# Masked keys and queries of the attention loop placed by transfers into zeroed tiles, with the weight packs loaded piece by piece inside the loop

### What is the reference?

```python
x_norm = _layer_norm(x, ln_gamma, ln_beta)
qkv = x_norm @ w_qkv.T + b_qkv                       # 16 heads of 8
scores = jnp.einsum('bhqd,bhkd->bhqk', q, k) * scale
attn = jax.nn.softmax(scores, axis=-1)
out = jnp.einsum('bhqk,bhkd->bhqd', attn, v)
...
x = x + _L0_attn_ref(_layernorm(x), ...)
x = x + _L0_xattn_ref(_layernorm(x), ctx_1024, ctx_1024, ...)
x = x + _L0_ffn_ref(_layernorm(x), ...)
x = x + _L1_attn_ref(_layernorm(x), ...)
x = x + _L1_xattn_ref(_layernorm(x), ctx_1024, ctx_1024, ...)
x = x + _L1_ffn_ref(_layernorm(x), ...)
```

### Which lines change?

The masked copies are no longer computed. The columns of the query and key weights are permuted on the host (`spread`), so that head h of a slice has partitions h, h+4, h+8, ... in place of 8 adjoining ones. SyncE then copies every fourth partition of kT and qT into the tile of its head by a transfer within SBUF, four transfers of 32 rows of 1 KB for the keys of an item and four for its queries. The other rows stay zero: GpSimd sets kx's second buffer and both buffers of qx to zero ahead of everything that it does for the loop. GpSimd's two products per item go away. The weight packs, 17 pieces, are issued by SyncE in the loop, two pieces per item in the order F, B, context, C, D, E, one behind the keys and one behind the queries, and no longer each after the landing of the one before. Some signals of a later stage share a semaphore.

```diff
-        t = sems("pipe", "xT qk_ps qk kx qx v_ps v nat rowmax parts max_ps maxT tsc exp pv recip heads headsT_ps headsT out_ps "
+        t = sems("pipe", "xT qk_ps qk v_ps v nat rowmax parts max_ps maxT tsc exp pv recip heads headsT_ps headsT out_ps "
                          "res plusbias")
+        keys_landed = [Signal(ctx.enter_context(nc.semaphore(f"pipe_keys_landed_{n}"))) for n in range(2)]
+        queries_landed = [Signal(ctx.enter_context(nc.semaphore(f"pipe_queries_landed_{n}"))) for n in range(2)]
         STEPS = range(-3, ITEMS + 2)
+        LOAD_ORDER = [(pack, n) for pack in ("F", "B", "context", "C", "D", "E") for n in range(PIECES[pack][1])]
...
-                wait(pe, t.kx, i + 1)
+                landed(pe, keys_landed, i)
...
-                wait(pe, t.qx, m + 1)
+                landed(pe, queries_landed, m)
...
-        def pipe_key_mask(pool, k):
-
-            wait(pool, t.qk, 2 * k + 1)
-            wait(pool, t.kx, k)
-            wait(pool, t.nat, 2 * (k - 1))
-            nc.gpsimd.tensor_tensor(kx2[:, k % 2, :, :], bc(kT4[:, k % 4, :], 1, HG), bc(w("headmask"), 2, TOK), ALU.mult).then_inc(t.kx.sem, 1)
+        def rows_of_head(h):
+
+            return slice(h, P, HG)
+
+        def landed(eng, signals, k):
+
+            eng.wait_ge(signals[k % 2].sem, signals[k % 2].at(16 * HG * (k // 2 + 1)))
+
+        def pipe_keys_spread(sp, k):
+
+            wait(sp, t.qk, 2 * k + 1)
+            wait(sp, t.nat, 2 * (k - 1))
+            for h in range(HG):
+                sp.dma_start(kx2[rows_of_head(h), k % 2, h, :], kT4[rows_of_head(h), k % 4, :]).then_inc(keys_landed[k % 2].sem, 16)
 
         def first_key_mask(dve):
 
             wait(dve, t.qk, 1)
-            nc.vector.tensor_tensor(kx2[:, 0, :, :], bc(kT4[:, 0, :], 1, HG), bc(w("headmask"), 2, TOK), ALU.mult).then_inc(t.kx.sem, 1)
-
-        def pipe_query_mask(pool, k):
-
-            wait(pool, t.qk, 2 * k + 2)
-            wait(pool, t.tsc, 2 * (k - 1))
-            nc.gpsimd.tensor_tensor(qx2[:, k % 2, :, :], bc(qT4[:, k % 4, :], 1, HG), bc(w("headmask"), 2, TOK), ALU.mult).then_inc(t.qx.sem, 1)
+            nc.vector.tensor_tensor(kx2[:, 0, :, :], bc(kT4[:, 0, :], 1, HG), bc(w("headmask"), 2, TOK), ALU.mult).then_inc(keys_landed[0].sem, 16 * HG)
+
+        def pipe_queries_spread(sp, k):
+
+            wait(sp, t.qk, 2 * k + 2)
+            wait(sp, t.tsc, 2 * (k - 1))
+            for h in range(HG):
+                sp.dma_start(qx2[rows_of_head(h), k % 2, h, :], qT4[rows_of_head(h), k % 4, :]).then_inc(queries_landed[k % 2].sem, 16)
+
+        def pipe_sp(sp, i):
+
+            if there(i + 1) and i + 1 > 0:
+                pipe_keys_spread(sp, i + 1)
+            if i >= 0:
+                load_piece(sp, 2 * i)
+            if there(i):
+                pipe_queries_spread(sp, i)
+            if i >= 0:
+                load_piece(sp, 2 * i + 1)
+
+        def load_piece(sp, m):
+
+            if m < len(LOAD_ORDER):
+                pack, n = LOAD_ORDER[m]
+                to, source, done = (context, ctx_in, load.context) if pack == "context" else (wt[pack], packs_in[pack], loads[pack])
+                piece = pieces_of(pack)[n]
+                sp.dma_start(to[:, piece], source[:, piece]).then_inc(done.sem, 16)
...
-            if there(i + 1) and i + 1 > 0:
-                pipe_key_mask(pool, i + 1)
-            if there(i):
-                pipe_query_mask(pool, i)
...
-            for p in ("B", "context", "F", "C", "D", "E"):
-                there_, source, landed = (context, ctx_in, load.context) if p == "context" else (wt[p], packs_in[p], loads[p])
-                for n, piece in enumerate(pieces_of(p)):
-                    sp.dma_start(there_[:, piece], source[:, piece]).then_inc(landed.sem, 16)
-                    sp.wait_ge(landed.sem, landed.at(16 * (n + 1)))
+            sp.wait_ge(init.blank.sem, init.blank.at(SPREADS_SET))
+            for i in STEPS:
+                pipe_sp(sp, i)
...
+            nc.gpsimd.memset(kx2[:, 1, :, :], 0.0).then_inc(init.blank.sem, 1)
+            nc.gpsimd.memset(qx2[:], 0.0).then_inc(init.blank.sem, 1)
...
+    spread = 32 * (r // 32) + DH * (r % HG) + r % 32 // HG
...
-        "headmask": (r[:, None] % 32 // DH == np.arange(HG)[None, :]).astype(f),
+        "headmask": (r[:, None] % HG == np.arange(HG)[None, :]).astype(f),
...
-        "A_wq": qkv[0:D].T, "A_wk": qkv[D:2 * D].T, "A_wv": qkv[2 * D:].T,
-        "A_bq": col(bqkv[0:D]), "A_bk": col(bqkv[D:2 * D]), "A_bv": over(bqkv[2 * D:]),
+        "A_wq": qkv[0:D][spread].T, "A_wk": qkv[D:2 * D][spread].T, "A_wv": qkv[2 * D:].T,
+        "A_bq": col(bqkv[0:D][spread]), "A_bk": col(bqkv[D:2 * D][spread]), "A_bv": over(bqkv[2 * D:]),
```

More of the change, by code:

```diff
@@ L39 @@
 ROUND = 1.5 * 2.0 ** 23
-ONES_SET, ROUND_SET, POWERS_SET, MAXES_SET = 1, 3, 5, 6
+ONES_SET, ROUND_SET, POWERS_SET, MAXES_SET, SPREADS_SET = 1, 3, 5, 6, 8
 PACKS = {
@@ L744, in dve_context @@
             dve.wait_ge(e.k.sem, e.k.at(1))
[L745 to L748, removed]
+            nc.vector.tensor_reduce(ksum[:], kT[:].rearrange("p (b m) -> p b m", m=S), AX.X, ALU.add).then_inc(e.keyside.sem, 1)
+            nc.vector.tensor_scalar(querybias[:], w("groupmask"), w("E_bq"), None, ALU.mult).then_inc(e.keyside.sem, 1)
+            dve.wait_ge(e.keyside.sem, e.keyside.at(KEYS_SUMMED))
+            nc.vector.tensor_tensor(ksb[:], bc(ksum[:], 2, H), bc(w("E_headblk"), 1, PB), ALU.mult).then_inc(e.keyside.sem, 1)
             dve_first_layer(dve)
         def pe_means(pe):
-            pe.wait_ge(e.ksb.sem, e.ksb.at(1))
+            pe.wait_ge(e.keyside.sem, e.keyside.at(SUMS_BY_HEAD))
             pe.wait_ge(e.q.sem, e.q.at(1))
@@ L1317, in tempered_act @@
             nc.scalar.activation(xT, psK[:, 0:TOK], ACT.Copy).then_inc(E1.s.xT.sem, 1)
-            act.wait_ge(e.querybias.sem, e.querybias.at(1))
+            act.wait_ge(e.keyside.sem, e.keyside.at(QUERYBIAS_DONE))
             act.wait_ge(e.q_ps.sem, e.q_ps.at(1))
@@ L2058, in build @@
             "s": signals(f"shift:{G - 1} shift_1:1 exp:{G} nans:2 pT:2 pT_odd:2 " + weighing), "tbank": (psT[0], psS[0], psS[1], psQ)})
-        e = sems("E", "k_ps v_ps k kx v querybias ksum ksb q_ps q mean_ps mean sq halves z z2 kept var h_ps h logt_ps "
+        e = sems("E", "k_ps v_ps k kx v keyside q_ps q mean_ps mean sq halves z z2 kept var h_ps h logt_ps "
                       "clipped over_t v_var layer")
+        KEYS_SUMMED, QUERYBIAS_DONE, SUMS_BY_HEAD = 1, 2, 3
         d = sems("D", "maps_ps inplace biasprod bias_ps biasT biases")
@@ L2216, in layouts @@
     c.update({
-        "B_wq": np.asarray(i["L0_xattn_w_q"]).T, "B_wk": grouped(i["L0_xattn_w_k"]).T, "B_wv": grouped(i["L0_xattn_w_v"]).T,
-        "B_bq": col(i["L0_xattn_b_q"]), "B_bk": col(grouped(i["L0_xattn_b_k"])), "B_bv": col(grouped(i["L0_xattn_b_v"])),
+        "B_wq": np.asarray(i["L0_xattn_w_q"])[spread].T, "B_wk": grouped(i["L0_xattn_w_k"])[spread].T, "B_wv": grouped(i["L0_xattn_w_v"]).T,
+        "B_bq": col(np.asarray(i["L0_xattn_b_q"])[spread]), "B_bk": col(grouped(i["L0_xattn_b_k"])[spread]), "B_bv": col(grouped(i["L0_xattn_b_v"])),
         "B_wo": np.asarray(i["L0_xattn_w_o"]).T, "B_bo": over(i["L0_xattn_b_o"]),
@@ L2257, in layouts @@
     c.update({
-        "E_wq": i["L1_xattn_Wq"].T, "E_wk": i["L1_xattn_Wk"].T, "E_wv": even_odd(i["L1_xattn_Wv"].T),
-        "E_bq": col(i["L1_xattn_bq"]), "E_bk": col(i["L1_xattn_bk"]), "E_bv": over(even_odd(i["L1_xattn_bv"])),
+        "E_wq": i["L1_xattn_Wq"][spread].T, "E_wk": i["L1_xattn_Wk"][spread].T, "E_wv": even_odd(i["L1_xattn_Wv"].T),
+        "E_bq": col(i["L1_xattn_bq"][spread]), "E_bk": col(i["L1_xattn_bk"][spread]), "E_bv": over(even_odd(i["L1_xattn_bv"])),
         "E_wo": i["L1_xattn_Wo"].T, "E_bo": over(i["L1_xattn_bo"]),
@@ L2263, in layouts @@
         "E_w3": blocks(np.repeat(i["L1_xattn_w3"].T, S, axis=1)), "E_b3": over(np.repeat(i["L1_xattn_b3"], 2 * H)),
-        "E_headblk": (r[:, None] // DH == np.arange(H)[None, :]).astype(f), "E_featscale": featscale.reshape(P, 6),
+        "E_headblk": (HG * (r[:, None] // 32) + r[:, None] % HG == np.arange(H)[None, :]).astype(f), "E_featscale": featscale.reshape(P, 6),
         "F_w1": i["L1_ffn_w1"].T, "F_cw": over(i["L1_ffn_conv_w"][:, 0, :].T), "F_cb": over(i["L1_ffn_conv_b"]),
```

### What did one profiled run look like?

One profiled execution on the slowest core, in us unless ns is written; L12 is line 12 of the kernel. 1 busy time (PEld: TensorE's weight loads), 2 busy tenths in 40 slices (PEclk: granted clock), 3 DMA queues, 4 the chain that ended last, 5 costly groups with the idle time before them and its releaser, 6 DMA issues.

```text
span 230.1 us, 7997 instructions; the slowest of 8 cores (227.0 to 230.1 us)
## 1 busy us (share of the span) xinstructions
PE 214.9 (93%) x3320; PEld 161.8 (70%) x3320; DVE 149.0 (65%) x415; ACT 132.1 (57%) x257; POOL 121.5 (53%) x169
## 2 busy tenths in 40 slices
PE   8799999999999999999999999999999898888893
PEld 5467767778777767787867668787777665666552
DVE  4254767779878767875776464885567229664543
ACT  2643567777766678765754546574477137570232
POOL 7378898888888987977624011243620076220100
PEclk9999999999999999999999997999999999999998
DMA  5343544545540000000000000000000000000000
GB/s 99 142 148 94 180 122 132 158 106 160 166 123 3 4 3 0 7 3 3 0 3 6 3 3 0 3 0 3 0 3 3 3 0 0 3 0 3 0 0 23
DMA packets 3347, 9.84 MB, mean 43 GB/s; under 512 B 368, under 2 KB 880, under 8 KB 3312
## 3 DMA queue, kind: packets, MB, share of 16 engines
q1 hardware_dynamic: 3312, 9.34, 14.1%
HBM read 9.21 MB, written 0.13 MB: 41 GB/s over the span
## 4 chain that ended last, share of the span: by engine, by line
PE 43%; POOL 17%; issue 14%; DVE 11%; ACT 10%; DMA 4%; POOLq 0%; SPq 0%; ACTq 0%; DVEq 0%
PE psO L1818 5%; POOL kx L2012 5%; POOL qx L2023 4%; POOL in_rstd L1516 3%; PE psT L1763 3%; PE psS L1754 3%; PE psS L1122 2%; DMA w_A<-weights_A 2%; PE psK L333 2%; DMA x<-x_tiles 2%; ACT kT L1944 2%; PE psQ L1884 2%; PE psO L439 2%; PE psV L1846 2%; PE psS L593 2%
## 5 line engine op out<-in xcount | busy, mean ns | idle before, releaser
L1578 DVE TENSOR_REDUCE maxes<-psS 128x16 f32<-128x1024 f32 x32 | 39.0, 1219 | 17.6 <-PE psS L1754 17.6
L1754 PE MATMUL psS<-kx,qT 32*64 32x256 f32 x512 | 35.4, 388 | 0.0
L2012 POOL TENSOR_TENSOR kx<-kT,w_A 128x1024 f32<-128x1024 f32 x15 | 28.4, 1893 | 12.0 <-ACT kT L1944 12.0
L1763 PE MATMUL psT<-qx,kT 32*64 32x256 f32 x512 | 33.6, 375 | 0.0
L2023 POOL TENSOR_TENSOR qx<-qT,w_A 128x1024 f32<-128x1024 f32 x16 | 30.3, 1893 | 2.4 <-PE psT L1763 2.4
L1531 ACT ACTIVATE xn<-x,in_shift,in_rstd 128x128 f32<-128x128 f32 x32 | 14.0, 485 | 17.4 <-POOL in_shift L1524 13.4
L1952 ACT ACTIVATE shifted<-psT 128x1024 f32<-128x1024 f32 x16 | 16.3, 1022 | 11.6 <-PE psT L1763 11.5
L1952 ACT ACTIVATE probs<-psT 128x1024 f32<-128x1024 f32 x16 | 16.4, 1022 | 10.1 <-PE psT L1763 10.0
L1763 PEld LDWEIGHTS psT<-qx,kT 32*64 32x64 f32 x512 | 20.1, 131 | 2.9
L333 PE MATMUL psK<-ones 128*128 128x256 bf16 x138 | 18.1, 273 | 2.7 <-DVE esums L793 1.7
L1754 PEld LDWEIGHTS psS<-kx,qT 32*64 32x64 f32 x512 | 16.2, 131 | 6.2 <-issue 3.3
(11 more groups left out here) (343 smaller groups left out, 473.7 us busy)
## 6 DMA issues: line engine op xcount, KB each, us to landing
w_D<-weights_D SPq DMA_DIRECT2D x4, 477.5 KB, 3.4
w_F<-weights_F SPq DMA_DIRECT2D x3, 512.0 KB, 3.5
context<-ctx_T SPq DMA_DIRECT2D x2, 512.0 KB, 4.3
w_D<-weights_D SPq DMA_DIRECT2D x2, 477.0 KB, 3.4
w_C<-weights_C SPq DMA_DIRECT2D x2, 418.5 KB, 3.4
x<-x_tiles SPq DMA_DIRECT2D x1, 768.0 KB, 4.8
w_C<-weights_C SPq DMA_DIRECT2D x1, 419.0 KB, 3.6
w_A<-weights_A SPq DMA_DIRECT2D x1, 329.0 KB, 5.0
```

The costliest lines, as they stand in the source:

```text
L1578: nc.vector.tensor_reduce(maxes[:, k % 2, 2 * half:2 * half + 2, 0:2 * HG], psSS[:, :].rearrange("p (g r m) -> p g r m", g=2, m=S), AX.X, ...
L1754: last = nc.tensor.matmul(psS[g % 2][o:o + 64, (b // 2) * 256:(b // 2) * 256 + 256], qT4[rows_of(g), k % 4, batch(b)], kx2[rows_of(g), k % ...
L1763: last = nc.tensor.matmul(psT[g % 2][64 * e:64 * e + 64, n * 256:n * 256 + 256], kT4[rows_of(g), k % 4, batch(b)], qx2[rows_of(g), k % 2, ...
L2012: nc.gpsimd.tensor_tensor(kx2[:, k % 2, :, :], bc(kT4[:, k % 4, :], 1, HG), bc(w("headmask"), 2, TOK), ALU.mult).then_inc(t.kx.sem, 1)
```

### What were the times without the change?

| | |
|---|---|
| median of 3 runs | 234.92 us (232.97 to 239.54) |
| profiled execution, its own time | 231.87 us |
| its span, slowest core (core 3) | 230.1 us |
| spans of the 8 cores | 227.0 to 230.1 us |
| PE busy | 214.9 us (93%) |
| DVE busy | 149.0 us (65%) |
| ACT busy | 132.1 us (57%) |
| POOL busy | 121.5 us (53%) |

### Did it help?

Change in run time: +3.4%.

The changed kernel took 241.70 us (median of 4 runs, 240.28 to 242.33) beside 233.94 us (232.58 to 239.54) of the kernel before in the same series: a ratio of 1.0343 with a 95% interval of 1.0249 to 1.0438, so 3.4% slower. The prediction said 236.0 us, 232.0 to 240.5, with no change beyond 2% as the likeliest case. It missed. In some executions single cores run at a lower granted clock and the whole takes some per cent longer, whatever the kernel; the ratios here leave those executions out.

What follows compares the result with a forecast made beforehand. The prediction took TensorE to bound the loop: 234.9 us before, - 0.4 for GpSimd's work removed, + 1.5 for zeroing at the start, mask transfers costing nothing, = 236.0 us, range 232.0 to 240.5.

Steps and rivals of the forecast that it cites:

- the one on the masks: Loop, masks moved to the DMA queue: keys and queries should land 1 to 2 us before TensorE asks.
- TensorE bounds the loop, and 3.8 us of GpSimd per step are off its path: Self-attention loop: TensorE sets the 6.58 us step; removing about 3.8 us of GpSimd returns 0.05 us per step, some 0.4 in all.
- The 17% that the chain of waits gave to GpSimd: Loop: GpSimd's share of the chain of waits, read as a recurrence beside TensorE at almost the same period.
- The rival: Loop: GpSimd's recurrence sets the 6.58 us step; 0.8 us less in eight steps, ending at 230.0 us; faster by over 2%: 0.10.
- Zeroing two tiles first delays the start by 2.4 us, of which 1.5 are left: Start: about 2.9 us of zeroing makes ScalarE's first normalisation 2.4 us later; 1.5 us counted at the first full step.
- some 6 us: Loop: keys are ready about a step before use, so mask transfers have this much room for latency.
- How long a landing takes: Loop, DMA queue: a piece of a pack lands in 3.4 us, with four small transfers behind it.
- The slow side: Loop: masks landing 1 us late behind pieces in eight steps give 244 us; slower by over 2%: 0.16.

### Why was the prediction wrong?

The step that failed is the one on the masks: "keys and queries should still land 1 to 2 us before TensorE asks". In the trace of the changed kernel TensorE waited on each of the eight cores, at step 3 or step 7, 0.75 to 2.1 us for the last query transfer, and the granted clock went to half speed with it (0.50 over 8 us on one core, with TensorE busy). The step with the wait took 10.7 to 12.9 us on seven of the cores, 9.7 on the eighth, where 6.5 to 6.9 is clean. This is the main cause of the measured 3.4%: at the end of the loop the median core is 8.6 us behind the kernel before (134.9 beside 126.3 us), of which 1.5 to 2 us is the start and about 7 us are these waits and the slow clock with them (on average per core 2.1 us of waits over 0.55 us and 3.9 us of clock, the rest shorter waits).

Point by point:

- **TensorE bounds the loop, and 3.8 us of GpSimd per step are off its path: right.** Clean steps took 6.6 us before and 6.5 after; 3.8 us less work of GpSimd per step bought under 0.1 us. The 17% that the chain of waits gave to GpSimd were not there to be had. The rival, in which GpSimd sets the step and the kernel gets faster, is out.
- **Zeroing two tiles first delays the start by 2.4 us, of which 1.5 are left: right in kind, a little low.** Step 0 ended at 22.4 instead of 19.6 us. With the shortest time that any core showed for each step, the changed loop would end at 127.8 us, 1.5 behind the kernel before as measured and 2.1 behind the same sum for it. The prediction had only the serial work; between 6 and 16 us the granted clock was also 0.66 to 0.83 on all cores after the change, where it was 1.00 before, and with the zeroing moved away it was 1.00 on seven of the eight. But taking this delay away saved nothing in the total: with the zeroing moved into an idle stretch, step 0 ended 2.5 us earlier and the kernel took 241.59 us (ratio 1.042 beside 1.034 without that move, the intervals overlap), since TensorE then met the late masks earlier.
- **Keys and queries have "some 6 us" of room for the latency of their transfers: wrong.** It left out what issuing costs. One transfer of 32 rows holds SyncE 0.59 us (plain loads had held it 0.33 to 0.42 us before), and a step has ten: 5.9 us of 6.5 at best. SyncE works in order, so an item's queries leave behind the next item's keys and a piece. On one core they left at 33.9 to 36.3 us and were asked for at 39.3, 3.6 us after the last one was issued, and landed at 41.0.
- **How long a landing takes: wrong.** The prediction took it from a piece alone (3.4 us). Behind a piece the four query transfers of 32 KB landed in 5.0 us at the median, without a piece in 1.8.
- **What a late mask costs: wrong in kind.** The slow side was put as 1 us late in each of eight steps, 244 us. In fact there were one to three waits over 0.55 us per core, and those with the slow clock cost two to seven times their length: 2.1 us of waiting and 4.2 us lost on core 2, 1.7 and 6.8 us on core 6, 1.3 and 9.7 us on core 0. Waits for keys of 0.7 to 1.3 us brought no slow clock. The cores differ in this, and the slowest of eight sets the time.

What the runs isolate: it takes both, the eight mask transfers and the pieces beside them. The totals alone do not tell these kernels apart, as the intervals of their ratios overlap; the traces do, each of one execution on eight cores. With the query masks alone back on GpSimd (six issues per step, pieces as they were) the long steps and the half clock in the loop vanished, and the ratio was 1.023 (1.015 to 1.032) beside 1.034 (1.025 to 1.044). It stayed that high because the start got 1.9 us longer, TensorE waiting 1.5 us for VectorE beside GpSimd's product, and because slower cores came back in two of the four executions. With all masks by transfer and no pieces in steps 0 to 5, those steps took 6.5 to 7.0 us on all cores, and with the pieces the stalls returned, at steps 8 to 10 on six cores (238.25 us). Halving the bytes at the same number of issues changed nothing that can be measured (240.75 us), and neither did another issuer help: with the pieces issued by GpSimd it took 243.53 us. The keys then landed in 2.7 to 5.2 us at the median on the three cores that were read, and on six cores TensorE also stood for 1.0 to 2.7 us between two products without a wait.

Still open: why single issues of SyncE take 1.0 to 2.4 us instead of 0.59 (they do so without pieces too); whether it is the number of issues or the queries' place behind the next item's keys and a piece that makes them late, as no run issued the same transfers in another order; why waits of about the same length bring the slow clock in one place and not in another; how much of the total the schedule of the pieces costs by itself, for which only the loop's end can be read (both masks back on GpSimd: 129.6 us, beside 126.3 before); and whether TensorE's stops of up to 2.7 us between two products without a wait are instructions that come late behind the pieces.

### What carries over to other kernels?

Work moved from a compute engine to transfers is priced in three parts: the issuing engine's time per transfer times their number per step, the landing beside whatever else is on the engines, and the place in the issuer's order. Add them up against the moment of use; here the issuing alone came to 5.9 of 6.5 us before any delay. Where TensorE is the bound, a wait of 1 to 2 us can cost far more (here 4 to 10 us): look at the granted clock behind it and at the slowest of the cores. And before taking work off an engine that the chain of waits names, look whether the bounding engine had any gap there.

### What did the runs show of the hardware?

- An issue of a 32-row transfer within SBUF, every fourth partition, held SyncE 0.59 us; a load of 128 full rows held it 0.33 us in the kernel before and 0.58 us in the loop after the change.
- A transfer of 32 KB landed in 1.8 us at the median where no piece was under way and in 4.5 to 5.3 us behind a piece of 512 KB in the same queue. With the pieces in another engine's queue it was up to 5.2 us at the median.
- A wait of 1.7 us with 8 busy us behind it at a granted clock of 0.50: the slow clock lasted longer than the idle time that came with it. Length alone does not decide: in the same trace waits of 1.18 and 1.27 us were followed by a clock of 1.00, one of 0.75 us by the slow one.
- In one execution the clock was 0.50 from 133 to 157 us on one core while TensorE was busy 23.75 of these 24 us.
- A subtraction of 128 x 32 elements on VectorE, 0.19 us otherwise, took 1.82 us on a core where GpSimd ran a product of 128 x 1024 elements (1.89 us) at the same time; on all eight cores TensorE waited 1.5 us behind it.
- TensorE can stand between two products of one unrolled run, where the code has no wait, when pieces of packs are being loaded: 0.44 to 2.08 us on four cores at one place with the masks on GpSimd and two pieces per step, 1.0 to 2.7 us on six cores with the pieces issued by GpSimd, and on none in the kernel before, whose longest gap in the loop was 0.54 us.
